# Loading the transposed context tiles first, and 20 warm-up matmuls for 9

**Profile.** One profiled execution on the slowest core, in us unless ns is written; L12 is line 12 of the kernel. 1 busy time (PEld: TensorE's weight loads), 2 busy tenths in 40 slices (PEclk: granted clock), 3 DMA queues, 4 the chain that ended last, 5 costly groups with the idle time before them and its releaser, 6 DMA issues.

```text
span 436.3 us, 6071 instructions; the slowest of 8 cores (432.9 to 436.3 us)
## 1 busy us (share of the span) xinstructions
PE 417.1 (96%) x2163; PEld 216.9 (50%) x2164; DVE 356.3 (82%) x771; ACT 272.9 (63%) x533; POOL 7.8 (2%) x13
## 2 busy tenths in 40 slices
PE   4996999999999999999999999999999999999886
PEld 1442444454455445555554555554555555557363
DVE  2668799952599979799986989999998999888962
ACT  3428783402356644666637859888988888797610
POOL 1000000000000000000000000000000000000410
PEclk8899999999999999999999999999999999999969
DMA  7998587642187755487760342436453433345501
GB/s 162 329 284 284 178 259 202 137 144 55 47 189 194 186 159 142 112 189 177 189 159 2 98 96 80 113 98 153 127 154 98 124 118 96 109 127 153 145 2 48
DMA packets 18206, 62.36 MB, mean 143 GB/s; under 512 B 2304, under 2 KB 2432, under 8 KB 18176
## 3 DMA queue, kind: packets, MB, share of 16 engines
q1 hardware_dynamic: 18176, 61.98, 53.2%
HBM read 61.45 MB, written 0.52 MB: 142 GB/s over the span
## 4 chain that ended last, share of the span: by engine, by line
PE 80%; DVE 9%; DMA 7%; issue 1%; ACT 1%; SPq 0%; DVEq 0%; ACTq 0%
PE psum L1023 40%; PE psum L982 14%; PE psum L1100 9%; PE psum L1129 7%; PE psum L1115 6%; DMA v_mem<-in_ctx_t 5%; PE psum L1034 2%; DMA stage<-in_wblk 2%; PE psum L1142 1%; DVE w_mem L627 1%; DVE h L927 1%; DVE c_mem L900 1%; DVE c_mem L632 1%; DVE w_mem L834 1%; PE psum L1054 1%
## 5 line engine op out<-in xcount | busy, mean ns | idle before, releaser
L1023 PE MATMUL psum<-w_mem,c_mem 128*128 128x512 f16 x768 | 172.6, 383 | 9.1 <-DVE w_mem L807 4.9
L1023 PEld LDWEIGHTS psum<-w_mem,c_mem 128*128 128x128 f16 x768 | 75.2, 98 | 99.7 <-issue 7.5
L627 DVE SCALAR_TENSOR_TENSOR w_mem<-stage,w_mem 128x1024 f16<-128x1024 f32 x86 | 102.6, 1218 | 3.1 <-ACT w_mem L450 2.5
L450 ACT ACTIVATE w_mem<-stage 128x1024 f16<-128x1024 f32 x86 | 88.7, 1068 | 8.7 <-DMA stage<-in_wblk 8.7
L497 ACT ACTIVATE junk<-psum 128x128 bf16<-128x128 f32 x96 | 25.3, 281 | 50.1 <-PE psum L1023 50.1
L591 ACT ACTIVATE c_mem<-psum 128x512 f16<-128x512 f32 x64 | 34.7, 596 | 21.4 <-PE psum L1115 21.3
L1100 PE MATMUL psum<-k_mem,q_mem 128*128 128x512 f16 x192 | 46.7, 379 | 0.4 <-DVE stat L834 0.3
L834 DVE CUSTOM_DVE_ANT_0 w_mem<-psum,maskt 128x1024 f32<-128x1024 f32 x32 | 39.0, 1219 | 8.0 <-PE psum L1100 4.5
L982 PE MATMUL psum<-w_mem,h_mem 128*128 128x512 f16 x192 | 43.9, 379 | 1.5 <-DVE h_mem L852 0.7
L1023 PE MATMUL psum<-w_mem,ht 128*128 128x512 f16 x192 | 42.9, 379 | 0.0
L900 DVE TENSOR_TENSOR c_mem<-psum,c_mem 128x512 f16<-128x512 f32 x64 | 41.0, 682 | 1.0 <-ACT c_mem L591 0.9
(11 more groups left out here) (156 smaller groups left out, 390.6 us busy)
## 6 DMA issues: line engine op xcount, KB each, us to landing
stage<-in_wblk SPq DMA_DIRECT2D x94, 512.0 KB, 5.1
k_mem<-in_ctx_kn SPq DMA_DIRECT2D x8, 512.0 KB, 5.8
v_mem<-in_ctx_t SPq DMA_DIRECT2D x6, 512.0 KB, 11.9
v_mem<-in_ctx_t SPq DMA_DIRECT2D x4, 256.0 KB, 7.7
stage<-in_wblk SPq DMA_DIRECT2D x4, 256.0 KB, 8.1
stage<-in_wra SPq DMA_DIRECT2D x1, 544.0 KB, 6.8
xa<-in_x SPq DMA_DIRECT2D x1, 512.0 KB, 10.5
q_mem<-in_bias SPq DMA_DIRECT2D x1, 512.0 KB, 5.9
```

Source lines behind the costliest of these rows:

```text
L450: nc.scalar.activation(parts(q, 0), staged(q), ACT.Copy, scale=WSC).then_inc(w_hi, 1)
L627: nc.vector.scalar_tensor_tensor(parts(q, 1), staged(q), WSC, parts(q, 0), ALU.mult, ALU.subtract)\
L1023: ins = nc.tensor.matmul(bank[u % UNIT_BANKS], left, w[r][:, k, :], start=(k == 0 and (l, r) == PASSES[0]), stop=(k == KC - 1 and (l, r) = ...
```

**Timings so far.**

- Time, median of 3 runs: 439.8 us
- Span of the profiled execution, slowest core: 436.3 us
- Spans of the 8 cores: 432.9 to 436.3 us
- TensorE busy: 417.1 us (96%)
- VectorE busy: 356.3 us (82%)
- ScalarE busy: 272.9 us (63%)
- TensorE idle from its first unit matmul (9.76) to 49.04 (0.27 + 0.28 + 2.75 + 0.67 + 0.55): 4.5 us
- Share of transfer engines busy, 10 to 40 us: 0.97 to 1.02
- Row-layout tiles, 8 loads of 512 KB, median from issue to landing: 5.8 us
- Weight pieces, 94 loads of 512 KB, median from issue to landing: 5.1 us
- Transposed tiles, 6 loads of 512 KB, median from issue to landing: 11.9 us

**Task.**

```python
x = x + _L0_xattn_ref(_layernorm(x), ctx_4096, ...)   # matmul(fake_quant(x1), fake_quant(x2))
x = x + _L0_ffn_ref(_layernorm(x), ...)               # x @ W_base.T + b_base + top-2 of 8 LoRA experts
x = x + _L1_xattn_ref(_layernorm(x), ctx_4096, ...)   # 32 heads, 8 key/value heads, rmsnorm on q and k
x = x + _L1_ffn_ref(_layernorm(x), ...)               # gated (top 16 of 64) bottleneck of 512
...
# inside _L1_xattn_ref
k = rmsnorm((ctx @ k_proj_w.T).reshape(B, KV, 8, 128)...)
v = (ctx @ v_proj_w.T).reshape(B, KV, 8, 128)...
attn = softmax(q @ k.T * scale + attention_mask)
out = (attn @ v) @ o_proj_w.T
```

**Patch.** The number of warm-up matmuls on a constant tile, which run before the first unit, goes from 9 to 20. The loads behind x are issued in another order: transposed tiles 3 to 7 first, then the row-layout tiles in turn with the pieces of the second value weights.

```diff
-WARM_UP, WARM_NORM = 9, 12
+WARM_UP, WARM_NORM = 20, 12
...
                 sp.dma_start(xa[:, :], x).then_inc(x_in, 16)
-                for n in range(KT - RING_T):
-                    load_ctx_t(RING_T + n)
-                    if n < RING_N:
-                        load_ctx(n)
-                    if n:
-                        load_w(PIECES + n - 1)
-                for n in range(RING_N, 6):
+                for n in range(RING_T, KT):
+                    load_ctx_t(n)
+                for n in range(RING_N):
+                    load_ctx(n)
+                    load_w(PIECES + n)
+                load_ctx(RING_N)
+                load_w(PIECES + RING_N)
+                for n in range(RING_N + 1, 6):
                     load_ctx(n)
```

**After the run.** New time over old: 1.0062, so slower.

| | before | after |
|---|---|---|
| Time, median | 439.86 us (6 runs) | 442.74 us (6 runs) |
| Ratio to before, 95% interval | | 1.0062 [1.0046, 1.0078] |
| Span of the slowest core in the profile | 436.3 us | 441.0 us |
| Spans of the 8 cores, median | 434.6 us | 438.9 us |
| Unit 6 starts, median of the 8 cores | 48.9 us | 53.1 us |

A forecast was written before the change was run, and what follows sets the result against it. The prediction took ScalarE's in-order queue as the bound before 49.04 us, where TensorE's nearly gapless run starts. It summed 0.3 + 1.0 to about 1.2 us saved, giving 438.6 us, with 8 in 10 between 436.3 and 441.3 us.

The forecast's parts named there:

- ScalarE's fixed order holds TensorE before 49 us: Before unit 6: ScalarE's in-order queue is the bound, with unit 1's copy behind transposed tile 5, which was waited for 5.28 us.
- TensorE has no gaps behind it: From 49.04 us on TensorE runs almost without gaps, so the change is worth how much earlier that row starts.
- transposed tile 5 would come at about 24 us: ScalarE's queue: the new load order brings transposed tile 5 from 32.30 us to about 24.
- The landing of row-layout tile 0: Ahead of unit 1's copy: issued at 27 us behind transposed tile 7, landing 5.8 us later, at 32.5 to 33.
- unit 1's copy, forecast 0.3 us earlier: ScalarE: row-layout tile 0's linear step starts about 0.3 us earlier than 33.27, and unit 1's copy comes at about 34.
- the gain of order: Round after unit 1's copy: transposed tiles 6 and 7 are there in advance, so one 1.06 us split no longer waits; 1.0 us.
- The rival that the prediction named: Row-layout tile 0 lands only near 36 us, unit 4 starts 2 us later, time 441.8 us; no chance of its own given.
- The warm-up at 0 on the chain: Units 0 to 2: twenty warm-up matmuls save at most 2 us there, but bank copies decide anyway, so 0 us gained.

**Why the prediction was wrong.**

It forecast 438.6 us, 1.2 us faster than before; measured were 442.74 us, 2.7 us slower by the ratio 1.0062 [1.0046, 1.0078], above the range of 436.3 to 441.3.

**The main cause.** SyncE issues loads in program order, and the changed order puts every row-layout tile behind transposed tiles 6 and 7, whose issue waits for slots. The row-layout tiles, which ScalarE must process between the copies that free TensorE's banks, so went out only from 28.1 us on (before, from 10.67), onto a queue that had run dry (transfer engines 0.37 busy from 22 to 26 us, before 1.00). Issuing row-layout tiles 0 and 1 ahead of transposed tile 6, with the rest of the change kept but for small shifts of the loads behind, took 436.84 us against 442.74: the loss turned into a gain, ratio 0.9939 [0.9921, 0.9957] to the kernel before. With the new order and the old 9 warm-ups the ratio was 1.0052 [1.0032, 1.0072], so the order makes most of the loss.

**That ScalarE's fixed order holds TensorE before 49 us** was right. The copies of units 1 and 2 moved by 1.9 and 4.3 us (medians of the cores), and unit 6 with them, by 4.2 us. That TensorE has no gaps behind it, so that this passes to the end, was right too. These are sizes of one pair of profiles; the timed loss is 2.7 us, so in a typical execution the terms below add up to less than here.

**That transposed tile 5 would come at about 24 us** holds as far as it matters: ScalarE took it up at 26.45 us, behind the copy of unit 0 and without a wait, in place of 32.30.

**The landing of row-layout tile 0** was taken at 32.5 to 33 us: an issue just behind tile 7 at 27 us, and 5.8 us to landing, the median of the kernel before. In the median of the cores the issue came at 28.3 us and the step 6.5 us behind it, at 34.8 (32.3 to 36.9): 1.3 us of the miss is the issue, 0.7 the landing. The issue of tile 7 came at 27.7 and not at 27, since VectorE, which also had the statistics of x to do, ended the split of tile 4 only at 27.71, though ScalarE had begun its part at 24.08. So unit 1's copy, forecast 0.3 us earlier, came 1.9 us later. (0.3 and 1.0 also add up to 1.3 and not 1.2; that changes nothing.)

**The step that failed** is the gain of order, the term of 1.0 in the sum: it counted the split of tile 6 that no longer waits, and no landing for row-layout tile 1. The split was free as forecast, at 35.89 us. But row-layout tile 1 had gone out at 29.05 us among six loads in 3.7 us, and landed after 12.0 us (also in the median of the cores): its step started at 41.2 us (median; 37.0 before). In place of a gain of 1.0 us stood a further loss of 2.4, from 1.9 at unit 1's copy to 4.3 at unit 2's. The median of 5.8 us could not have shown it: in the kernel before the first three row-layout loads took 13.1, 12.8 and 17.0 us, and only the later ones about 5. They did no harm there, as tile 1 was issued at 13.89 us and landed some 10 us before its step.

In the stretch 32 to 36 us the transfers moved 180 GB/s per core with the engines fully busy (332 before). The Trainium skill, HBM Reference, Specifications, puts the effective bandwidth per core at about 358 GB/s. Before, the trace is near it in this stretch (332 GB/s); in the stretch in which those six loads are under way it is at half, and there the measurement decides. With the three row-layout tiles ahead of the weight pieces but all of them left behind tile 7, the wait only passed to the first weight piece, and the time was 442.11 us.

**The rival that the prediction named**, row-layout tile 0 near 36 us, unit 4 2 us later and 441.8 us, had the right side and the right tile (unit 1's copy, which frees unit 4's bank, came 1.9 us later), and lacked the second tile.

**The warm-up at 0 on the chain** was nearly right. Alone, with the old order of loads, it gave 1.0015 [1.0004, 1.0026], a loss of 0.7 us of which the cause stays open. In the whole change the three first matmuls ran at the full clock (0.81 us, before 1.44), and unit 3 ended only 0.2 us earlier, as it waits for copies and weights.

**The clock of TensorE was not in the sum.** After 3.92 us of waiting for unit 4, TensorE's granted clock fell on the slowest core (0.62 from 36 to 40 us), and unit 5 took 7.03 us, where at full clock it takes 5.34. VectorE had freed unit 6's bank at 52.57 us, and unit 6 started at 53.69, so about 1 us of that core's loss is this:

```profile
51.88 0.69 DVE L699 SCALAR_TENSOR_TENSOR v_mem<-psum,v_mem 128x512 f16<-128x512 f32 x1 [1.85 <-ACT v_mem L489]
```

The Trainium skill, TensorE: Matmul & The Clock Gate, Part 1, says that an idle TensorE goes back to its low clock of 1.2 GHz; this trace agrees. The low clock comes without the longer warm-up too: with 9 warm-ups and the new order the clock was 0.59 in the same stretch. But it does not explain the loss over the cores. The kernel before has it too, on three cores (0.57, 0.58 and 0.74 from 36 to 40 us, after waits of 2.2 to 2.5 us). And VectorE freed unit 6's bank at 48.4 us before and 52.8 after (medians of the cores), 4.3 us later, which is all that unit 6's start moved by. Only two cores of the changed kernel, the slowest among them, started unit 6 some 1 us behind its bank.

**What to carry to other kernels.**

In an in-order load queue, a load that waits for a slot is a barrier for all behind it; so before such a load put everything that has a free buffer already and that some engine's fixed order will ask for soon. When a load order is changed, walk the consumer's order step by step and give each load its own issue and landing time, not only the first that moves; and take that time from loads in the same stage, since a median over the whole kernel hides it (5.8 us here, where the first three of the eight took 12.8 to 17.0). A load that takes 13 us is harmless if it goes out early, and a load that takes 6 is not if it goes out late. A longer warm-up is worth its time only if the first units, and not the copies behind them, decide.

**What the runs showed of the hardware.**

Transfer engines can show full busy shares at half the delivered rate: 180 GB/s per core from 32 to 36 us in the changed kernel, against 332 before, both at shares near 1.0 (medians of the 8 cores). It also shows with row-layout tiles 0 and 1 sent early (172 GB/s), and in a milder form in the kernel before, whose transfer engines had not gone idle: 224 GB/s at a share of 0.99 from 24 to 28 us. So a restart of all eight queues after the same stall cannot be the only reason; what sets the rate was not tested. And 5.4 us by the ratios, 5.9 by the medians, of a 440 us kernel hung on the places of a few 512 KB loads, with no byte more or less.
